# A second layer norm split between ScalarE and VectorE, and one group's third layer made token by token

## The chip, the cores and the metric

The kernel runs on the eight cores of one Trainium2 chip, one program on all of them. Each core has the queries of half a batch entry and the keys of the whole entry, 1024 tokens; core 2b + h has half h of entry b. The cores exchange nothing. The metric is the device time in microseconds (us) of the slowest core, as the median of several runs.

The engines are TensorE (PE, with its weight loads as PEld), VectorE (DVE), ScalarE (ACT), GpSimd (POOL) and SyncE (SP). Each takes its own instructions in the order in which they are written, and waits on semaphores for the others.

## The reference

A feed-forward block with weights of plus and minus one, an attention block whose scores go through sigmoid, tanh and relu before the softmax, and the same feed-forward block again. `layernorm` has no gain and no bias.

```python
def ffn(x):                              # 256 x 512, 512 x 512, 512 x 128, entries +-1
    h = concatenate([x, -x])
    h = 2 * relu(s0 * (h @ w(k0)))
    h = 2 * relu(s1 * (h @ w(k1)))
    return s2 * (h @ w(k2))

def attention(x):
    q, k, v = x @ Wq.T + bq, x @ Wk.T + bk, x @ Wv.T + bv
    qk = q @ k.T
    theta = 0.5 + 0.2 * sigmoid(qk) + 0.15 * tanh(qk) + 0.1 * relu(qk)
    return softmax(theta) @ v @ Wo.T + bo

x = x + 0.5 * ffn(layernorm(x))
x = x + attention(layernorm(x))          # this layernorm is the "second layer norm"
x = x + 0.5 * ffn(layernorm(x))
```

x is 4 x 1024 x 128. Each core gives 512 rows of the result.

## The kernel before

**Groups.** A core's 1024 tokens are eight tiles of 128, taken in pairs: groups 0 to 3 are the four pairs in the first feed-forward block; groups 4 and 5 are the first two pairs again, in the second. Features stand on the partitions through the three layers, so a product has 256 columns, one per token of a group. Every activation is kept as two fp32r parts, high and low (`HI`, `LO`): ACT writes the high part from the bank, DVE writes what is left as the low part (`h1_low`, `h2_low`, `key_low`), and PE multiplies both.

**First block, per group.** PE transposes x, runs `layer_0` (8 products), `layer_1` (32) and `layer_2` (8, into one bank). ACT copies the layer's output to SBUF (`ffn_out`), PE turns it back to tokens (`transpose_ffn`, 2 transposes), and DVE adds it to x (`residual`, 2 instructions, scaled by `token_scale` from POOL's `token_factor`). Groups 4 and 5 differ in one point: the third layer of group 5 is made token by token (`layer_2_by_token`): the activation is the stationary operand and the weights are the moving one, 128 columns, 8 products for each of the 2 tiles, and DVE's `residual_tile` reads the bank, with no copy and no transpose.

**Second layer norm, per group.** DVE takes `statistics` (2 instructions) and `aggregate` (2), POOL raises variance plus epsilon to the power -0.5 (`reciprocal_std`, 2 instructions), and DVE applies it: `normalise`, one tensor_scalar (subtract the mean, multiply by the reciprocal) for each tile. PE then transposes the normalised tiles (`transpose_keys`), ACT writes `key_high` and `key_full`, DVE `key_low`.

**Attention.** `queries` for groups 0 and 1; `scores(h, j)` for key half h and query tile j: 3 products of 512 columns each. Half 0 of the keys is groups 0 and 1, half 1 is groups 2 and 3, so every score with h = 1 needs groups 2 and 3 through the layer norm. ACT takes two tanh of each score, DVE the relu with its row maximum (`relu_max`), and two additions (`add_full`, `shift_add`); PE transposes the sum (`transpose_theta`), ACT takes exp, and PE multiplies with the values (`attend_both`). `values`, the two folds of weights and `attend_both` are fp32: each of their products is written once in the program and stands twice in the trace.

**What sets the order.** Nothing is scheduled at run time. The stream of each engine is written out by hand, wait by wait, in the functions of its block, and the lists ahead of the kernel (`LAYER_1`, `STATISTICS`, ...) tell `nth` at which count of a semaphore an item is done. The tables `..._BANK` give each product one of eight PSUM banks; a bank's next writer waits for its last reader.

The lines of the trace are those of helpers: L948 is every product of `run_steps`, L622 the low parts, L400 the high parts, L633 `residual`, L640 `residual_tile`, L646 `statistics`, L651 `aggregate`, L656 `normalise`, L409 `ffn_out`, L413 `key_high`, L671 `relu_max`, L676 `shift_add`, L681 `add_full`, L984 `transpose_ffn`, L989 `transpose_keys`, L993 `values`, L1009 `transpose_theta`, L1014 `attend_both`.

Of the kernel before, what the change touches and what calls it, by code (L numbers as in the profile page):

```python
# [13 lines left out]
P = 128  # L14
# [31 lines left out]
EXPS = [(0, 1), (0, 0), (1, 0), (1, 1), (0, 2), (1, 2), (0, 3), (1, 3)]
STATISTICS = [(1, 0), (0, 0), (2, 0), (3, 0), (0, 1), (1, 1), (2, 1), (3, 1), (5, 2), (4, 2)]
X_LOW = [0, 1, 2, 3, 4, 5]
FIRST_DVE = [1]
MIDDLE_DVE = [0, 1, 2, 3]  # L50
H1_LOW = [(0, 0), (0, 1), (1, 1), (1, 0), (2, 1), (2, 0), (3, 1), (3, 0), (4, 0), (4, 1), (5, 1), (5, 0)]
AGGREGATES = [(1, 0), (3, 0), (0, 0), (2, 0), (0, 1), (1, 1), (2, 1), (3, 1), (4, 2), (5, 2)]
H2_LOW = [(0, 0), (0, 1), (1, 0), (1, 1), (2, 0), (2, 1), (3, 1), (3, 0), (4, 0), (4, 1), (5, 1), (5, 0)]
RESIDUALS = [0, 1, 2, 3, 4]
NORMALISED_DVE = [0, 1, 2, 3]
KEY_LOW = [0, 1, 2, 3]
QUERY_LOW = [0, 1]
# [22 lines left out]
KEY_BANK = (6, 5, 4, 6)  # L80
VALUE_BANK = (5, 5, 2, 2)
QUERY_BANK = (4, 2)
SCORE_BANK = ((0, 1, 3, 7), (0, 1, 3, 4))
THETA_BANK = ((6, 5, 3, 0), (6, 2, 2, 5))
ATT_BOTH_BANK = (1, 0, 3, 1)
# [7 lines left out]
def macaron_kernel(nc, x, w, b, bo, k0, k1, k2, s, out):  # L93
# [19 lines left out]
    with ExitStack() as ctx:  # L113
# [3 lines left out]
        def sem(name):  # L117
            return ctx.enter_context(nc.semaphore(name))
# [33 lines left out]
        xn = sb("xn", [P, 2 * NJ, D])  # L152

# [74 lines left out]
        normalised_dve = sem("normalised_dve")  # L228
        first_weights_act = sem("first_weights_act")
# [52 lines left out]
        def _(sp):  # L282
# [11 lines left out]
            sp.wait_ge(residual_tile_done, 2)  # L294
# [4 lines left out]
        def _(pool):  # L299
# [1030 lines left out]
```

## Time and profile before

| | us |
|---|---|
| median of 3 runs | 70.71 (70.55 to 70.81) |
| the profiled execution, whole | 70.65 |
| its span on the slowest core (core 6) | 68.5 |
| spans of the eight cores | 67.4 to 68.5 |
| PE busy | 64.2 |
| DVE busy | 51.9 |
| ACT busy | 36.5 |
| POOL busy | 13.9 |

The span is the time from a core's first instruction to its last. The profiled execution took 2.15 us more than the span of its slowest core. The granted clock of TensorE is full in all slices of the page but the last, when PE has ended. Matmuls overlap in the trace (one of 256 columns is shown with 286 ns, though one starts every 118 ns), so the busy share of PE says little; the distance from one start to a later one says what a stretch of products costs.

### The profile page before, as it was taken

What the parts mean: (1) busy time and instruction counts of PE and PEld (TensorE: products, weight loads), DVE (VectorE), ACT (ScalarE), POOL (GpSimd) and SP (SyncE); (2) the same over time, 40 slices, a digit from 0 to 9 for tenths busy, and PEclk for the clock granted to TensorE, in tenths of its full rate; (3) what the DMA queues carried; (4) which work ended last, traced back from release to release, by engine and by line L of the source; (5) the groups of instructions that cost most, each with busy time, mean ns of one, the idle gap of its engine ahead of it and who ended that gap; (6) DMA issues with size and microseconds to landing.
All of it is one profiled execution on the core that took longest, in us unless ns stands there. A gap on an engine that the chain in (4) does not pass through costs nothing.

```text
span 68.5 us, 1362 instructions; the slowest of 8 cores (67.4 to 68.5 us)
## 1 busy us (share of the span) xinstructions
PE 64.2 (94%) x512; PEld 60.6 (89%) x512; DVE 51.9 (76%) x151; ACT 36.5 (53%) x77; POOL 13.9 (20%) x43
## 2 busy tenths in 40 slices
PE   5999999999999999999997988999999999999950
PEld 5958999999999999999984858979999999999940
DVE  0018799999149799999999999999996573754760
ACT  0723707661083653188869659999548323633500
POOL 5400061070700047682050000000000000006510
PEclk9999999999999999999999999999999999999996
DMA  0698600000000000000000000000000000000004
GB/s 0 177 218 195 166 11 10 0 0 0 0 0 0 0 5 0 10 0 0 0 5 0 0 0 0 0 0 10 0 0 0 0 0 0 0 10 0 0 10 143
DMA packets 2248, 1.66 MB, mean 24 GB/s; under 512 B 322, under 2 KB 2114, under 8 KB 2242
## 3 DMA queue, kind: packets, MB, share of 16 engines
q1 hardware_dynamic: 1826, 1.31, 7.9%
q10 hardware_dynamic: 416, 0.26, 1.2%
q8 instruction: 4, 0.07, 0.4%
q14 instruction: 2, 0.02, 0.1%
HBM read 1.31 MB, written 0.26 MB: 23 GB/s over the span
## 4 chain that ended last, share of the span: by engine, by line
PE 67%; DVE 27%; issue 1%; DVEq 0%
PE bank L948 39%; PE bank L1014 11%; PE bank L1009 6%; PE bank L1023 5%; DVE terms L671 5%; DVE h L622 4%; DVE x_sb L633 4%; DVE xn L656 3%; PE bank L916 3%; DVE stats L646 3%; DVE terms L681 3%; DVE key_t L661 2%; PE bank L927 2%; DVE mean_var L651 1%; DVE terms L676 1%
## 5 line engine op out<-in xcount | busy, mean ns | idle before, releaser
L948 PE MATMUL bank<-h,w 128*128 128x256 f32 x232 | 32.2, 286 | 0.0
L948 PEld LDWEIGHTS bank<-h,w 128*128 128x128 f32 x232 | 29.1, 189 | 0.0
L622 DVE SCALAR_TENSOR_TENSOR h<-bank,h 128x512 fp32r<-128x512 f32 x24 | 16.0, 682 | 7.4 <-ACT h L400 7.4
L400 ACT ACTIVATE h<-bank 128x512 fp32r<-128x512 f32 x24 | 13.6, 598 | 11.0 <-PE bank L948 10.7
L1014 PE MATMUL bank<-value,p_t 128*128 128x130 f32 x64 | 8.3, 277 | 0.0
L948 PE MATMUL bank<-xn_t,w 128*128 128x256 f32 x48 | 8.3, 285 | 0.0
L1014 PEld LDWEIGHTS bank<-value,p_t 128*128 128x128 f32 x64 | 7.8, 192 | 0.1
L948 PE MATMUL bank<-key_t,query_t 128*128 128x512 f32 x24 | 7.3, 421 | 0.5 <-ACT key_t L413 0.5
L332 POOL TENSOR_TENSOR token_scale<-mean_var,eps_mhalf 128x2 f32<-128x2 f32 x6 | 1.2, 195 | 32.3 <-DVE mean_var L651 32.3
L948 PEld LDWEIGHTS bank<-xn_t,w 128*128 128x128 f32 x48 | 6.7, 189 | 0.0
L436 ACT ACTIVATE p_t<-bank 128x512 f32<-128x512 f32 x8 | 4.8, 604 | 2.0 <-PE bank L1009 2.0
L676 DVE SCALAR_TENSOR_TENSOR terms<-terms,row_max,tanh_h 128x512 f32<-128x512 f32 x8 | 5.7, 744 | 0.0
L395 ACT ACTIVATE xn_t<-bank 128x256 fp32r<-128x256 f32 x6 | 2.3, 385 | 6.3 <-PE bank L916 6.2
L948 PEld LDWEIGHTS bank<-key_t,query_t 128*128 128x128 f32 x24 | 4.2, 189 | 1.3 <-ACT key_t L413 0.7
L681 DVE SCALAR_TENSOR_TENSOR terms<-tanh_f,terms 128x512 f32<-128x512 f32 x8 | 5.3, 681 | 0.0
L1009 PE MATMUL bank<-ident,terms 128*128 128x128 f32 x32 | 4.8, 275 | 0.5 <-DVE terms L676 0.4
L432 ACT ACTIVATE tanh_f<-bank 128x512 f32<-128x512 f32 x8 | 4.7, 613 | 0.7 <-DVE terms L671 0.7
L428 ACT ACTIVATE tanh_h<-bank 128x512 f32<-128x512 f32 x8 | 4.9, 610 | 0.2
L646 DVE BATCH_NORM_STATS2 stats<-x_sb 128x6 f32<-128x128 f32 x20 | 4.7, 282 | 0.1
L1009 PEld LDWEIGHTS bank<-ident,terms 128*128 128x128 f32 x32 | 3.6, 141 | 1.2 <-ACT value L424 0.8
L1023 PE MATMUL bank<-const-bfloat16-1.0 128*128 128x128 bf16 x32 | 3.7, 307 | 0.8 <-PEq L1318 0.8
L335 POOL TENSOR_TENSOR token_scale<-token_scale,eps_mhalf 128x2 f32<-128x2 f32 x6 | 4.3, 718 | 0.5
(77 smaller groups left out, 73.7 us busy)
## 6 DMA issues: line engine op xcount, KB each, us to landing
k_u<-k_dram ACTq DMA_DIRECT2D x2, 128.0 KB, 3.9
x_sb<-x_dram SPq DMA_DIRECT2D x2, 128.0 KB, 3.1
x_sb<-x_dram SPq DMA_DIRECT2D x1, 256.0 KB, 5.4
w_raw<-w_dram SPq DMA_DIRECT2D x1, 256.0 KB, 5.9
out_dram<-x_sb SPq DMA_DIRECT2D x2, 128.0 KB, 1.7
k_u<-k_dram SPq DMA_DIRECT2D x1, 128.0 KB, 3.7
k_u<-k_dram SPq DMA_DIRECT2D x1, 64.0 KB, 5.2
bo_wide<-bo_dram SPq DMA_DIRECT2D x1, 64.0 KB, 5.0
```

What stands on the lines that cost most here:

```text
L400: nc.scalar.activation(out_ap, z, ACT.Relu).then_inc(done, 1)
L428: nc.scalar.activation(tanh_h[:, h, j, :], score_ps(h, j), ACT.Tanh, scale=0.5).then_inc(tanh_half_done, 1)
L432: nc.scalar.activation(tanh_f[:, h, j, :], score_ps(h, j), ACT.Tanh).then_inc(tanh_full_done, 1)
L436: nc.scalar.activation(p_t[:, h, j, :], theta_ps(h, j), ACT.Exp, scale=K_RELU).then_inc(exps_done, 1)
L622: nc.vector.scalar_tensor_tensor(out_ap, z, 0.0, high.bitcast(F32), ALU.max, ALU.subtract).then_inc(done, 1)
L646: last = nc.vector.bn_stats(stats[:, ln, j, :], x_sb[:, j, :])
L676: nc.vector.scalar_tensor_tensor(terms[:, h, j, :], terms[:, h, j, :], row_max[:, 1, j:j + 1], tanh_h[:, h, j, :], ALU.subtract, ALU.add). ...
L681: nc.vector.scalar_tensor_tensor(terms[:, h, j, :], tanh_f[:, h, j, :], K_TANH / (K_SIGMOID / 2), terms[:, h, j, :], ALU.mult, ALU.add).th ...
L948: last = nc.tensor.matmul(out_ap, lhs, rhs, start=(n == 0 and bool(at & START)), stop=(n == len(made) - 1 and bool(at & DONE)), skip_group ...
L1009: last = nc.tensor.transpose(theta_ps(h, j)[:, cols], terms[:, h, j, cols], ident[:])
L1014: last = nc.tensor.matmul(att_both_ps(j), p_t[:, h, j, t * P:(t + 1) * P], value[:, h * NJ + t, :], start=(t == 0 and bool(at & START)), s ...
L1023: nc.tensor.matmul(bank[b_][:, 0:P], ones, ones, start=True, stop=True)
```

## The change

- ACT applies the second layer norm of groups 0, 1 and 2. It computes the affine form: `negative_mean` (1 instruction, 2 columns), then in `normalise` the shift, minus mean times reciprocal, for each tile (2 instructions of 1 column), a wait for its own two results, and 2 instructions of 128 columns. A new semaphore, `normalised_act`, releases `transpose_keys` of these groups.
- DVE keeps `normalise` of group 3 alone.
- The third layer of group 3 is made token by token, as group 5's was: 16 products of 128 columns in place of 8 of 256, no `ffn_out(3)`, no `transpose_ffn(3)`; `residual_tile` twice in place of `residual(3)`.
- All streams are in a new order, and the banks are given anew.

```diff
-LAYER_2_BY_TOKEN = [(5, 0), (5, 1)]
+LAYER_2_BY_TOKEN = [(3, 0), (3, 1), (5, 0), (5, 1)]
-NORMALISED_DVE = [0, 1, 2, 3]
+NORMALISED_DVE = [3]
+NEGATIVE_MEANS = [0, 1, 2]
+NORMALISED_ACT = [0, 1, 2]
...
+            def negative_mean(g):
+                nc.scalar.activation(neg_mean[:, unit(g)], mean_var[:, 1, unit(g), 0], ACT.Copy,
+                                     scale=-1.0).then_inc(negative_means, 1)
+
+            def normalise(g):
+                k = NORMALISED_ACT.index(g)
+                for j in TILES[g]:
+                    nc.scalar.activation(ln_shift[:, j:j + 1], rstd[:, 1, j:j + 1], ACT.Copy,
+                                         scale=neg_mean[:, j:j + 1]).then_inc(ln_shifts, 1)
+                act.wait_ge(ln_shifts, 2 * (k + 1))
+                for j in TILES[g]:
+                    last = nc.scalar.activation(xn[:, j, :], x_sb[:, j, :], ACT.Identity, bias=ln_shift[:, j:j + 1],
+                                                scale=rstd[:, 1, j:j + 1])
+                last.then_inc(normalised_act, 1)
...
-            pool.wait_ge(aggregates_done, nth(AGGREGATES, 1, 0))
-            token_factor(1)
-            pool.wait_ge(aggregates_done, nth(AGGREGATES, 0, 0))
             token_factor(0)
             pool.wait_ge(aggregates_done, nth(AGGREGATES, 0, 1))
             reciprocal_std(0)
+            token_factor(1)
             token_factor(2)
```

**PE, the third layer of group 3.** `bank_1<-h2,w2` before is `layer_2(3)`, `bank_4` and `bank_2<-key_t,w_query` are `queries`. Before:

```order
L948 MATMUL bank_1<-h2,w2 128x256 [waits h2_high_done]
L948 MATMUL bank_1<-h2,w2 128x256
L934 MATMUL bank_7<-ident,w_raw 128x128
L948 MATMUL bank_1<-h2,w2 128x256 [waits h2_high_done]
L948 MATMUL bank_1<-h2,w2 128x256
L948 MATMUL bank_2<-key_t,w_query 128x256 [waits key_high_done]
L948 MATMUL bank_1<-h2,w2 128x256 [waits h2_low_done]
L948 MATMUL bank_1<-h2,w2 128x256
L948 MATMUL bank_1<-h2,w2 128x256 [waits h2_low_done]
L948 MATMUL bank_1<-h2,w2 128x256
L948 MATMUL bank_2<-key_t,w_query 128x256
L948 MATMUL bank_2<-key_t,w_query 128x256 [waits key_low_done]
```

In the changed kernel:

```order
L1028 MATMUL bank_3<-ident,xn 128x128 [waits normalised_act,residual_done]
L1028 MATMUL bank_3<-ident,xn 128x128
L987 MATMUL bank_2<-w2,h2 128x128 [waits h2_low_done]
L987 MATMUL bank_2<-w2,h2 128x128
L987 MATMUL bank_5<-w2,h2 128x128 x2
L987 MATMUL bank_5<-w2,h2 128x128 [waits h2_high_done]
L987 MATMUL bank_5<-w2,h2 128x128 x3
L987 MATMUL bank_2<-w2,h2 128x128 x2
L987 MATMUL bank_5<-w2,h2 128x128 [waits h2_low_done]
L987 MATMUL bank_5<-w2,h2 128x128
L987 MATMUL bank_2<-w2,h2 128x128 x4
```

The eight products of 256 columns, spread among the queries, have become sixteen of 128 columns behind `transpose_keys(1)`, and the queries of group 1 come behind them.

**ACT, around the normalisation of groups 1 and 2.** `key_t<-bank` is `key_high`, `key_f<-bank` is `key_full`. Before:

```order
L413 ACTIVATE key_t<-bank_6 128x256 [waits keys_ps]
L400 ACTIVATE h2<-bank_3 128x512 [waits z2_ps]
L400 ACTIVATE h2<-bank_0 128x512 [waits z2_ps]
L413 ACTIVATE key_t<-bank_5 128x256 [waits keys_ps]
L388 ACTIVATE wo_t<-bank_7 128x128 [waits wo_ps]
L420 ACTIVATE query_t<-bank_4 128x256
L417 ACTIVATE key_f<-bank_6 128x256
L409 ACTIVATE ffn_t<-bank_1 128x256 [waits y_ps]
```

In the changed kernel:

```order
L419 ACTIVATE key_t<-bank_1 128x256 [waits keys_ps]
L406 ACTIVATE h2<-bank_2 128x512 [waits z2_ps]
L426 ACTIVATE neg_mean<-mean_var 128x2 [waits aggregates_done]
L432 ACTIVATE ln_shift<-rstd,neg_mean 128x1 [waits negative_means,reciprocal_stds]
L432 ACTIVATE ln_shift<-rstd,neg_mean 128x1
L436 ACTIVATE xn<-x_sb,ln_shift,rstd 128x128 [waits ln_shifts]
L436 ACTIVATE xn<-x_sb,ln_shift,rstd 128x128
L406 ACTIVATE h2<-bank_6 128x512 [waits z2_ps]
L423 ACTIVATE key_f<-bank_3 128x256 [waits keys_ps]
L419 ACTIVATE key_t<-bank_3 128x256
L441 ACTIVATE query_t<-bank_0 128x256
```

The normalisation of group 1 stands between the two high parts of group 3's second layer, and waits for POOL; `ffn_out(3)` is gone.

**DVE, between the residual of group 0 and that of group 1.** Before:

```order
L622 SCALAR_TENSOR_TENSOR h2<-bank_2,h2 128x512 [waits h2_high_done]
L651 BN_AGGR mean_var<-stats 128x2 [waits statistics_done]
L651 BN_AGGR mean_var<-stats 128x2
L622 SCALAR_TENSOR_TENSOR h2<-bank_0,h2 128x512 [waits h2_high_done]
L622 SCALAR_TENSOR_TENSOR h1<-bank_5,h1 128x512
L656 TENSOR_SCALAR xn<-x_sb,mean_var,rstd 128x128 [waits reciprocal_stds]
L656 TENSOR_SCALAR xn<-x_sb,mean_var,rstd 128x128
L633 SCALAR_TENSOR_TENSOR x_sb<-bank_1,token_scale,x_sb 128x128 [waits ffn_ps]
```

In the changed kernel:

```order
L683 BN_STATS stats<-x_sb 128x6 [waits residual_done]
L683 BN_STATS stats<-x_sb 128x6
L659 SCALAR_TENSOR_TENSOR h1<-bank_6,h1 128x512 [waits h1_high_done]
L688 BN_AGGR mean_var<-stats 128x2 [waits statistics_done]
L688 BN_AGGR mean_var<-stats 128x2
L683 BN_STATS stats<-x_sb 128x6 x2
L659 SCALAR_TENSOR_TENSOR h2<-bank_7,h2 128x512 [waits h2_high_done]
L659 SCALAR_TENSOR_TENSOR h2<-bank_4,h2 128x512 [waits h2_high_done]
L670 SCALAR_TENSOR_TENSOR x_sb<-bank_7,token_scale,x_sb 128x128 [waits ffn_ps,token_factors]
L670 SCALAR_TENSOR_TENSOR x_sb<-bank_7,token_scale,x_sb 128x128
```

`normalise(0)` is gone from between them; the low part of `h1` stands ahead of the aggregates, and the first statistics of group 3 (`BN_STATS ... x2`) have come in, whose aggregate follows behind that of group 1.

## Rows read from the trace of the kernel before

**Rows 1.** The page, part 1: busy time (share of the span) and instructions of each engine.

```profile
PE 64.2 (94%) x512; PEld 60.6 (89%) x512; DVE 51.9 (76%) x151; ACT 36.5 (53%) x77; POOL 13.9 (20%) x43
```

**Rows 2.** The chain that ended last: start us, us, engine, output, line, count.

```profile
11.99 10.60 PE bank L948 x90
...
22.94 0.62 DVE x_sb L633 x2
...
25.99 0.54 DVE xn L656 x2
...
32.04 0.42 DVE xn L656 x2
...
40.45 0.67 DVE terms L676
...
48.64 0.90 PE bank L1014 x8
...
50.72 0.44 PE bank L1009 x4
...
55.73 9.09 PE bank L948 x78
```

**Rows 3.** Timeline of PE: start us, us, line, operation, count, [idle before, releaser].

```profile
22.43 0.38 PE L984 MATMUL bank<-ident,ffn_t 128*128 128x128 f32 x2
...
32.69 0.38 PE L989 MATMUL bank<-ident,xn 128*128 128x128 f32 x2
...
37.33 2.36 PE L948 MATMUL bank<-key_t,query_t 128*128 128x512 f32 x9 [0.47 <-ACT key_t L413]
39.52 0.60 PE L993 MATMUL bank<-w_val,key_f 128*128 128x128 f32 x4
39.89 0.95 PE L948 MATMUL bank<-key_t,query_t 128*128 128x512 f32 x3
41.26 0.63 PE L1009 MATMUL bank<-ident,terms 128*128 128x128 f32 x4 [0.42 <-DVE terms L676]
...
48.04 0.60 PE L1009 MATMUL bank<-ident,terms 128*128 128x128 f32 x4
...
63.82 1.01 PE L948 MATMUL bank<-w,h 128*128 128x128 f32 x8
64.66 0.41 PE L984 MATMUL bank<-ident,ffn_t 128*128 128x128 f32 x2
```

**Rows 4.** Timeline of DVE, 22 to 29 us.

```profile
23.58 0.49 DVE L646 BATCH_NORM_STATS2 stats<-x_sb 128x6 f32<-128x128 f32 x2
...
24.57 0.24 DVE L651 BATCH_NORM_AGGREGATE mean_var<-stats 128x2 f32<-128x6 f32 x2
...
26.43 0.60 DVE L633 SCALAR_TENSOR_TENSOR x_sb<-bank,token_scale,x_sb 128x128 f32<-128x128 f32 x2
```

**Rows 5.** Timeline of ACT, 30 to 38 us.

```profile
30.98 0.28 ACT L388 ACTIVATE wo_t<-bank 128x128 f32<-128x128 f32 x1
31.16 0.38 ACT L420 ACTIVATE query_t<-bank 128x256 fp32r<-128x256 f32 x1
31.42 0.39 ACT L417 ACTIVATE key_f<-bank 128x256 f32<-128x256 f32 x1
...
33.11 0.38 ACT L413 ACTIVATE key_t<-bank 128x256 fp32r<-128x256 f32 x1 [0.20 <-PE bank L989]
...
36.37 0.59 ACT L428 ACTIVATE tanh_h<-bank 128x512 f32<-128x512 f32 x1
36.89 0.38 ACT L413 ACTIVATE key_t<-bank 128x256 fp32r<-128x256 f32 x1
```

**Rows 6.** Timeline of POOL, 24 to 28 us.

```profile
24.90 0.20 POOL L344 TENSOR_TENSOR rstd<-mean_var,eps_mhalf 128x2 f32<-128x2 f32 x1 [6.21 <-DVE mean_var L651]
...
25.85 0.19 POOL L332 TENSOR_TENSOR token_scale<-mean_var,eps_mhalf 128x2 f32<-128x2 f32 x1
...
26.91 0.29 POOL L338 TENSOR_SCALAR token_scale<-token_scale,ffn_scale 128x2 f32<-128x2 f32 x1
```

More of the change, by code:

```diff
@@ L80 @@
[L80 to L85, printed above, removed]
+W0_BANK = (5, 0)
+S_BANK = 0
+SIGN_BANK = 4
+WO_BANK = 1
+W_QUERY_BANK = 5
+W_VAL_BANK = 4
+X_BANK = (2, 5, 6, 4, 3, 2)
+Z1_BANK = ((1, 2), (5, 0), (6, 4), (6, 2), (3, 0), (3, 7))
+Z2_BANK = ((7, 3), (1, 0), (4, 7), (6, 2), (0, 4), (1, 2))
+Y_BANK = (5, 3, 0, None, 3)
+Y_TILE_BANK = (None, None, None, (5, 2), None, (7, 6))
@@ L724, in _ @@
             weight_sums()
-            aggregate(1, 0)
-            dve.wait_ge(h2_high_done, nth(H2_HIGH, 0, 0))
-            h2_low(0, 0)
+            statistics(1, 0)
             dve.wait_ge(b_in, 16)
@@ new lines, in _ @@
+            layer_0(3, [(1, 0, START)])
+            layer_1(1, [(0, 1, 0, 0)])
+            pe.wait_ge(h2_low_done, nth(H2_LOW, 0, 0))
+            pe.wait_ge(h1_high_done, nth(H1_HIGH, 2, 0))
+            layer_1(2, [(1, 1, 0, START)])
+            layer_1(1, [(1, 2, 1, 0)])
+            pe.wait_ge(last_weights_done, 1)
+            layer_2(0, [(1, 0, START)])
+            layer_0(3, [(1, 1, DONE)])
+            layer_1(1, [(1, 3, 1, 0), (0, 2, 1, 0)])
+            layer_2(0, [(0, 0, 0)])
+            layer_1(1, [(0, 0, 1, 0)])
@@ new lines, in _ @@
+            pe.wait_ge(h1_low_done, nth(H1_LOW, 2, 1))
+            layer_1(2, [(0, 1, 0, START), (1, 3, 1, 0)])
+            layer_1(1, [(1, 0, 0, 0)])
+            layer_1(2, [(1, 2, 0, 0), (1, 3, 0, 0)])
+            layer_1(1, [(0, 3, 0, 0)])
+            layer_2(0, [(1, 1, 0)])
+            layer_1(2, [(1, 1, 1, 0)])
+            layer_1(1, [(1, 0, 1, DONE)])
+            layer_1(2, [(0, 1, 1, 0)])
+            layer_1(1, [(0, 0, 0, 0)])
+            layer_2(0, [(0, 1, DONE)])
+            layer_0(3, [(0, 1, START)])
@@ L1126, in _ @@
-            pe.wait_ge(residual_done, nth(RESIDUALS, 1))
+            layer_1(3, [(1, 1, 1, 0)])
+            pe.wait_ge(h2_low_done, nth(H2_LOW, 2, 0))
+            layer_2(2, [(0, 1, DONE)])
+            pe.wait_ge(normalised_act, nth(NORMALISED_ACT, 0))
+            transpose_keys(0)
+            layer_1(3, [(1, 3, 0, 0), (0, 1, 0, 0), (1, 0, 0, 0), (0, 1, 1, 0), (1, 1, 0, DONE)])
             pe.wait_ge(ffn_out_done, nth(FFN_OUT, 2))
             transpose_ffn(2)
-            layer_1(3, [(0, 3, 1, 0), (0, 0, 1, 0), (1, 1, 0, 0)])
@@ L1148, in _ @@
-            pe.wait_ge(h2_low_done, nth(H2_LOW, 3, 0))
-            layer_2(3, [(0, 1, DONE)])
-            queries(1, [(0, 0, 0)])
-            pe.wait_ge(key_low_done, nth(KEY_LOW, 1))
-            queries(1, [(0, 1, DONE)])
-            pe.wait_ge(key_full_done, nth(KEY_FULL, 0))
-            fold_value()
-            scores(0, 0, [(0, 0, START)])
-            pe.wait_ge(ffn_out_done, nth(FFN_OUT, 3))
-            transpose_ffn(3)
-            pe.wait_ge(normalised_dve, nth(NORMALISED_DVE, 2))
@@ L1159, in _ @@
-            transpose_keys(2)
-            scores(0, 0, [(0, 1, 0), (1, 0, DONE)])
-            pe.wait_ge(value_weights_done, 1)
-            pe.wait_ge(key_full_done, nth(KEY_FULL, 1))
+            pe.wait_ge(residual_done, nth(RESIDUALS, 2))
+            pe.wait_ge(normalised_act, nth(NORMALISED_ACT, 1))
+            transpose_keys(1)
+            pe.wait_ge(h2_low_done, nth(H2_LOW, 3, 1))
+            layer_2_by_token(3, 1, [(1, 0, START)])
+            layer_2_by_token(3, 0, [(1, 0, START)])
@@ new lines, in _ @@
+            pe.wait_ge(query_low_done, nth(QUERY_LOW, 0))
+            scores(0, 1, [(0, 1, START), (1, 0, 0), (0, 0, DONE)])
+            pe.wait_ge(residual_tile_done, nth(RESIDUAL_TILES, 3, 0))
+            scores(0, 0, [(0, 0, START), (1, 0, 0), (0, 1, DONE)])
+            pe.wait_ge(normalised_act, nth(NORMALISED_ACT, 2))
+            transpose_keys(2)
+            pe.wait_ge(query_low_done, nth(QUERY_LOW, 1))
+            scores(0, 3, [(1, 0, START)])
+            scores(0, 2, [(0, 0, START)])
```

573 lines of the change are left out of this document (284 added, 289 removed).

## The prediction

> **What bounds the kernel now.** Read the busy times first: PE is busy for 64.2 of 68.5 us, DVE for 51.9, ACT for 36.5 [rows 1]. Then the chain that ended last. It runs on PE up to 22.6 us, on DVE from `residual(0)` at 22.94 to a `shift_add` at 40.45, and on PE again to the end [rows 2]. So the middle is VectorE's: the second layer norm, the low parts and the first score terms stand there in one unbroken row, and `normalise` is in it three times ahead of the first scores of key half 1, 0.54 us at 25.99 and 0.42 at 32.04 the first and last [rows 2].
>
> But PE has little room beside it. Its prices: a product of 256 columns 10.60 / 90 = 0.118 us, a transpose 0.44 / 4 = 0.11, one of `attend_both` 0.90 / 8 = 0.112 [rows 2]; a score product (39.52 - 37.33) / 9 = 0.243, one by token (64.66 - 63.82) / 8 = 0.105 [rows 3]. From `transpose_ffn(0)` at 22.43 to `transpose_theta(1, 2)` at 48.04 [rows 3] PE has 68 products of 256 columns (8.0), 24 of 512 (5.8), 32 of `attend_both` (3.6), and 57 others of one tile, fp32 ones counted twice (6.3): 23.7 of 25.6 us. The slack is 1.9. The row shows 0.47 of it before the scores of half 1, which wait for `key_high(3)`, and 0.42 before `transpose_theta(0, 1)` [rows 3]. Behind 48 us nothing is idle: 9.09 us for the last 78 products of the chain are 0.117 each [rows 2]. Whatever DVE gives back, PE can turn at most 1.9 us into time.
>
> **The change, part by part.**
>
> *Third layer by token.* Sixteen products at 0.105 (1.68) replace eight at 0.118 (0.94) and two transposes (0.22): PE gets 0.52 us more, in the stretch that has 1.9 to spare. The best that can be had is 1.4 us. The Trainium skill, "TensorE: Matmul & The Clock Gate", section "Back-to-back issue gap", gives about 81 ns for a sustained product of 128 columns and 131 for one of 512. The rows show 105 and 243, so the trace does not agree and the measurement decides; by the page's 81 the sixteen would be 1.30 us, PE would get 0.14, and the time would be near 70.1.
>
> *DVE.* Three of four `normalise` leave it, about 0.5 each: 1.5 us. Against that `statistics(3, 0)` (0.49) and `aggregate(3, 0)` (0.24) [rows 4], done before ahead of 22.9, now stand between `residual(0)` and the scores: 0.73 back. Net 0.75 less.
>
> *ACT.* The trace has no instruction of one column. A 128-column one lasts 0.28 and lets the next start after 0.18; a 256-column one 0.38 and 0.26 [rows 5]. The line through both gives one column some 0.17 and 0.08. Upper bound: no less than the 128-column one, 0.28 and 0.18. Lower bound: nothing, if it hides under its neighbours. I take the line, since the slope over three widths is straight (512 columns start the next after 0.52 [rows 5]). Then, from POOL's result: two shifts 0.08 + 0.17, two tiles 0.18 + 0.28, 0.71 us; by the upper bound 0.92. On DVE it was 0.54. ACT has waits to hide the work itself; what counts is the latency and who is queued behind.
>
> *Order.* `transpose_ffn(0)` has 10 products of 256 columns fewer ahead of it: 22.43 - 1.18 = 21.25. `residual(0)` then waits not for it but for `h2_low(1, 0)` ahead of it on DVE: its last product ends about 0.5 us before the transposes, a high and a low part are 0.6 each, and ACT makes `ffn_out(0)` in between: 22.1, against 22.94. Now POOL: `token_factor(1)` is moved behind `reciprocal_std(0)`. `reciprocal_std` takes 0.95 (24.90 to 25.85) and `token_factor` 1.35 (to the end at 27.20) [rows 6]. `aggregate(0, 1)` ends near 24.0, so POOL is through at 26.4. PE reaches `transpose_ffn(1)` after 40 products of 256 columns and 5 of one tile, at 21.25 + 4.72 + 0.55 = 26.5. So `residual(1)` starts at 26.9, 0.45 later than the 26.43 of before [rows 4], though DVE has been free since 25.5. The first relief is given back here.
>
> **The walk from there.** PE is full, so its position is a count of products, and each wait is compared with it.
> - `transpose_keys(0)`: PE 27.2; ACT's `normalise(0)` is done at 26.3. No wait.
> - `transpose_keys(1)`: 23 products and 6 of one tile later, PE 30.6. `aggregate(1, 1)` ends 1.6 behind 26.9, POOL at 29.5, ACT 0.71 later, 30.2. Margin 0.35.
> - `h2_high(3, 0)` is queued behind it on ACT: 30.3 to 30.9, needed at 31.2; its low part is needed at 31.85 and done at 31.6. Margins 0.3 and 0.25.
> - `transpose_keys(2)`: 2 transposes, 16 products by token, 3 queries and 6 scores behind 30.6: 34.3 (before 32.69 [rows 3]; but half of the scores of half 0 are now ahead of it). `key_high(2)` follows after 0.42, as in 32.69 to 33.11 [rows 3, 5].
> - `key_high(3)`: on ACT `key_high(2)`, two `tanh_full`, `key_full(2)` and a `tanh_half` stand ahead of it: 0.26 + 3 x 0.52 + 0.26 = 2.08 behind 34.72, so 36.8, against 36.89 [rows 5]. Its input is ready: `normalise(3)` on DVE ends near 35.9.
> - The scores of half 1 therefore start at 37.2 to 37.25, against 37.33; PE is idle for some 0.7 us ahead of them, more than the 0.47 of before.
> - From there 13 scores and 12 `values` (0.37 / 4 = 0.09 each, 39.52 to 39.89 [rows 3]) lead to `transpose_theta(0, 1)` at 41.55. Before it stood at 41.26, with a score and two `values` (0.43) still to do. So the gain is 0.1. DVE ends its `shift_add(0, 1)` at 40.9 and is no more the bound there.
> - In the score terms `transpose_theta(0, 0)` waits 0.4 us for `value_out(3)`, which has its bank and stands on ACT behind four others. Then 4 `transpose_theta` and 4 `attend_both` run through: `transpose_theta(1, 2)` at 47.85 against 48.04, 0.15 to 0.2 earlier.
> - The last block has the same products, and its order asks for nothing that comes late: `layer_2(4)` now stands behind all of `layer_1(5)`, 8 products that cover the parts of group 5.
>
> The sum is against the profiled execution's own 70.65: 70.65 - 0.15 = 70.5. That lies 0.2 below the median of 70.71, and within 0.5%, about what a measurement of this kernel can tell from no change (0.35 us).
>
> **The rivals.**
>
> *A: the relief reaches PE.* If my waits are too long (the shifts hide under their neighbours, POOL releases `residual(1)` at 26, ACT's queue ahead of `key_high(3)` is shorter), `key_high(3)` comes when PE does, near 36.6, and the wait for `value_out(3)` goes: 0.7 + 0.4 on top of 0.15 is about 1.2, 69.4; half of it 69.9. For it: DVE has 0.75 us less, PE has 1.9 of slack. Against: ACT's four full-width instructions are counted from a PE position, not from DVE.
>
> *B: the ACT and POOL path becomes the bound; slower.* The place is `normalise(1)` with `h2_high(3, 0)` behind it. POOL, ACT's three waits and two dependent steps have a margin of 0.35 there, and the low part behind them 0.25. If the path from `aggregate(1, 1)` is over 0.35 us longer than walked, each further tenth moves the third layer of group 3, then `residual_tile`, then keys 2 and 3. With the upper bound on all seven instructions and 0.1 us for each of four hand-overs it is 0.7 longer: 0.4 past the margin, the same again at group 2 covered by PE: 70.5 + 0.4 to 0.8, 70.9 to 71.3. The Trainium skill, "ScalarE: Activation LUTs", section "Rules for kernel authors", speaks against the change: it sends additions and multiplications to VectorE, and budgets some 0.3 us for an ACTIVATE with a column as bias, plus 0.83 ns an element. By it, an estimate, a group would take 0.6 + 0.8 us behind POOL, and the time would be near 71.1; the rows' 0.28 for 128 columns stand against the 0.41 it gives, and the rows decide.
>
> *C: the change does not do what it says for time*, PE's 0.52 fully exposed because no wait shrinks: 71.2. It needs the wait for `key_high(3)` to stay at 0.47 and all others; the walk has it otherwise only by tenths, so a part of it is in B's chance.
>
> **Chances and range.** The forecast (70.35 to 71.05) 0.40; A 0.35; B and C together 0.25. Range 69.6 to 71.3: it takes in half of A's bounds and both ends of B. Faster by over 0.5% 0.35, within 0.5% 0.40, slower by over 0.5% 0.25.
>
> **What the profile after would show.** Right, step by step: `transpose_ffn(0)` near 21.3; `residual(1)` near 26.9 with DVE idle for about a microsecond before it, released by POOL or PE; three ACT `normalise` of 0.7 us each and none that PE waits for; PE idle some 0.7 us before `key_high(3)` releases the scores of half 1 at about 37.2; the start of `transpose_theta(1, 2)` at 47.85. Wrong: PE waiting for `xn` from ACT or for `h` in 30 to 32 us (B); the scores of half 1 starting before 36.8 (A); one-column ACT instructions of 0.25 us or more; by-token products above 0.12 us in the middle; any PE wait behind 50 us, where I count none.

## The result, and the profile after

The changed kernel takes 72.02 us (median of 4 runs, 71.82 to 72.1) against 70.76 of the kernel before in the same comparison: 1.0184 times as long, 95% interval 1.0149 to 1.0219. That is slower by 1.3 us, and outside the predicted range of 69.6 to 71.3. Some executions of a kernel are 1 to 2 us slower, with one or a few cores behind the others; the medians are of all runs, the ratios and their intervals leave such runs out. The spans are 68.9 to 69.6 us, against 67.4 to 68.5.

The page after, part 1; it answers to [rows 1]:

```profile
PE 65.0 (93%) x518; PEld 62.0 (89%) x518; DVE 50.2 (72%) x145; ACT 40.3 (58%) x91; POOL 13.9 (20%) x43
```

DVE has 1.7 us less and ACT 3.8 more, as the change says. PE has 0.8 more. The timeline of PE of the slowest core (core 4), which answers to [rows 3]:

```profile
21.56 0.38 PE L1023 MATMUL bank<-ident,ffn_t 128*128 128x128 f32 x2
...
26.89 0.38 PE L1023 MATMUL bank<-ident,ffn_t 128*128 128x128 f32 x2
...
27.59 0.38 PE L1028 MATMUL bank<-ident,xn 128*128 128x128 f32 x2
...
30.66 0.48 PE L987 MATMUL bank<-key_t,w_query 128*128 128x256 f32 x2
31.51 0.41 PE L1028 MATMUL bank<-ident,xn 128*128 128x128 f32 x2 [0.37 <-ACT xn L436]
31.68 1.98 PE L987 MATMUL bank<-w,h 128*128 128x128 f32 x16
33.49 0.57 PE L987 MATMUL bank<-key_t,w_query 128*128 128x256 f32 x3
33.90 1.56 PE L987 MATMUL bank<-key_t,query_t 128*128 128x512 f32 x6
35.29 0.38 PE L1028 MATMUL bank<-ident,xn 128*128 128x128 f32 x2
35.43 1.41 PE L987 MATMUL bank<-key_t,query_t 128*128 128x512 f32 x5
37.05 0.44 PE L1028 MATMUL bank<-ident,xn 128*128 128x128 f32 x2 [0.22 <-DVE xn L693]
...
38.21 2.36 PE L987 MATMUL bank<-key_t,query_t 128*128 128x512 f32 x9 [0.27 <-ACT key_t L419]
...
42.68 0.60 PE L1048 MATMUL bank<-ident,terms 128*128 128x128 f32 x4
43.73 0.63 PE L1048 MATMUL bank<-ident,terms 128*128 128x128 f32 x4 [0.45 <-ACT value L445]
...
49.12 0.60 PE L1048 MATMUL bank<-ident,terms 128*128 128x128 f32 x4
...
59.23 5.92 PE L987 MATMUL bank<-h,w 128*128 128x256 f32 x48
64.99 1.01 PE L987 MATMUL bank<-w,h 128*128 128x128 f32 x8
65.84 0.40 PE L1023 MATMUL bank<-ident,ffn_t 128*128 128x128 f32 x2
```

Four waits are shown, 1.31 us in sum, against 0.47 + 0.42 before [rows 3]: 0.42 more, a third of the loss. A bracket counts from the end of the product before, and products overlap, so PE loses more at each than it shows; the account of the prediction below counts it from start to start. Two rows tell of PE's work. The sixteen short products take (33.49 - 31.68) / 16 = 0.113 us each, not 0.105. And the last 48 products of 256 columns, which both kernels have, take (64.99 - 59.23) / 48 = 0.1200 us each. Before it was (63.82 - 58.16) / 48 = 0.1179 on core 6, whose row is the first here, and (63.01 - 57.57) / 48 = 0.1133 on core 0 (timeline of PE, kernel before; the row at 63.82 stands in [rows 3]):

```profile
58.16 5.82 PE L948 MATMUL bank<-h,w 128*128 128x256 f32 x48
```

```profile
57.57 5.61 PE L948 MATMUL bank<-h,w 128*128 128x256 f32 x48
63.01 1.01 PE L948 MATMUL bank<-w,h 128*128 128x128 f32 x8
```

All eight cores show 0.120 after, and either 0.113 or 0.118 before, though shapes and operands are the same and the granted clock is 1.00 in this stretch on each.

ACT's timeline shows what `normalise(1)` costs there (it answers to [rows 5]), and the groups by line give the means of one instruction:

```profile
29.97 0.48 ACT L432 ACTIVATE ln_shift<-rstd,neg_mean 128x1 f32<-128x1 f32 x2
30.49 0.88 ACT L436 ACTIVATE xn<-x_sb,ln_shift,rstd 128x128 f32<-128x128 f32 x2
31.27 0.58 ACT L406 ACTIVATE h<-bank 128x512 fp32r<-128x512 f32 x1
```

```profile
L436 ACT ACTIVATE xn<-x_sb,ln_shift,rstd 128x128 f32<-128x128 f32 x6 | 2.6, 488 | 0.1
...
L432 ACT ACTIVATE ln_shift<-rstd,neg_mean 128x1 f32<-128x1 f32 x6 | 1.4, 286 | 0.1
...
L426 ACT ACTIVATE neg_mean<-mean_var 128x2 f32<-128x2 f32 x3 | 0.6, 204 | 0.9 <-DVE mean_var L688 0.9
...
L390 ACT ACTIVATE w<-bank,half_sign 128x256 fp32r<-128x256 f32 x1 | 0.5, 474 | 0.3 <-PE bank L966 0.3
L394 ACT ACTIVATE wo_t<-bank 128x128 f32<-128x128 f32 x1 | 0.3, 280 | 0.0
```

From the first shift to the end of the second tile it is 30.49 + 0.88 - 29.97 = 1.40 us, twice the 0.71 walked. The tile instruction of 128 columns lasts 0.49 us, where `wo_out`, of 128 columns too, lasts 0.28; the shift, of one column, lasts 0.29. The tile instruction reads SBUF and not a bank, but that is not what the rows put the difference down to: it takes its scale and its bias each from a column of one value per partition, where `wo_out` has constants. One such column costs 0.08 to 0.09 us: 0.47 against 0.38 for 256 columns that read a bank (`w<-bank,half_sign` against `query_high` [rows 5]), 0.286 against 0.204 for one or two columns that read SBUF (`ln_shift` against `neg_mean`). Two of them on 0.28 give 0.45, an estimate from these rows, which leaves 0.04 for all else.

### The profile page after: what moved, and what is told of

Same layout as the page of the kernel before. It is cut to its first block, busy times and chain, and to the rows that moved or that the text cites. A ratio compares the mean times of both kernels' runs of the same rounds, so it can differ in the third digit from the quotient of the medians.

```text
span 69.6 us, 1383 instructions; the slowest of 8 cores (68.9 to 69.6 us)
## 1 busy us (share of the span) xinstructions
PE 65.0 (93%) x518; PEld 62.0 (89%) x518; DVE 50.2 (72%) x145; ACT 40.3 (58%) x91; POOL 13.9 (20%) x43
## 3 DMA queue, kind: packets, MB, share of 16 engines
q1 hardware_dynamic: 1826, 1.31, 8.0%
HBM read 1.31 MB, written 0.26 MB: 23 GB/s over the span
## 4 chain that ended last, share of the span: by engine, by line
PE 71%; DVE 13%; ACT 9%; issue 1%; POOL 1%; DVEq 0%
PE bank L987 44%; PE bank L1053 10%; PE bank L1062 5%; PE bank L1048 5%; DVE terms L708 5%; DVE terms L718 3%; ACT xn L436 3%; PE bank L955 2%; DVE x_sb L670 2%; ACT tanh_h L449 1%; ACT ln_shift L432 1%; PE bank L966 1%; POOL rstd L354 1%; PE bank L1023 1%; DVE key_t L698 1%
## 5 line engine op out<-in xcount | busy, mean ns | idle before, releaser
L987 PE MATMUL bank<-h,w 128*128 128x256 f32 x224 | 30.8, 286 | 0.0
L987 PEld LDWEIGHTS bank<-h,w 128*128 128x128 f32 x224 | 28.3, 191 | 0.0
```

Source lines behind the costliest of these rows:

```text
L987: last = nc.tensor.matmul(out_ap, lhs, rhs, start=(n == 0 and bool(at & START)), stop=(n == len(made) - 1 and bool(at & DONE)), skip_group ...
```

## Experiments

Two theories stood at the start. *Exposed*: by token and the extra waits lie on a PE that had no slack. *ScalarE*: the 1.40 us of `normalise` are what delays the keys. A third came with the 0.120 us: a fault of *place*, since the two small tensors `neg_mean` and `ln_shift` (32 bytes a partition each) are allocated ahead of `h1` and `h2` and move both by 64 bytes. All times are compared with the kernel before, run beside them on the same chip (medians 70.57 to 70.77).

**Place.** First, after with its two tensors allocated last, and before with 64 unused bytes:

```diff
-        neg_mean = sb("neg_mean", [P, 2 * NJ])      # ahead of h1, h2
-        ln_shift = sb("ln_shift", [P, 2 * NJ])
...
+        neg_mean = sb("neg_mean", [P, 2 * NJ])      # behind rden
+        ln_shift = sb("ln_shift", [P, 2 * NJ])
```

> The changed kernel with its two new small tensors (neg_mean, ln_shift, 32 bytes each) allocated behind all others, so that xn_t, h1, h2, key_t lie at the addresses of the kernel before; nothing else differs. Theory P (place): the 120 ns from one 256-column product to the next, steady on all eight cores of the changed kernel against 113 to 118 before, comes from the 64 bytes by which h1 and h2 moved; here it is 113 to 118 again, some 190 of the products stand in PE-bound stretches, 190 x 2 to 7 ns = 0.4 to 1.2 us, and the time is 70.8 to 71.6 (changed kernel 72.02). Theory L (latency alone): all of the loss is in the wait of transpose_keys(1) for ScalarE, the spacing has nothing to do with the place; 71.9 to 72.1 and the spacing stays at 120.

```diff
         xn = sb("xn", [P, 2 * NJ, D])
+        unused = sb("unused", [P, 16])
```

> The kernel before with one unused tensor of 64 bytes between xn and xn_t: the addresses of the changed kernel, the program of the kernel before. Theory P: 256-column products 120 ns apart on all cores in the full stretches, some 190 x 2 to 7 ns: 71.1 to 71.9 (before 70.71). Theory L: no change, 70.6 to 70.9.

The first took 71.22 us, ratio 1.0071 (1.0039 to 1.0103): 0.8 of the loss is gone, by an edit that changes no instruction. The second took 71.40, ratio 1.0095 (1.0066 to 1.0125). PE's rows of the last 48 products, of the first (core 0) and the second (core 0):

```profile
58.89 5.60 PE L987 MATMUL bank<-h,w 128*128 128x256 f32 x48
64.33 1.01 PE L987 MATMUL bank<-w,h 128*128 128x128 f32 x8
```

```profile
58.48 5.92 PE L949 MATMUL bank<-h,w 128*128 128x256 f32 x48
64.24 1.01 PE L949 MATMUL bank<-w,h 128*128 128x128 f32 x8
```

0.1133 and 0.1200. So the place costs about 0.7 us in the kernel before and 0.8 in the kernel after. Which property of it? Five more runs moved `w0` to `w2` and `h1`, `h2` by hand, by unused tensors as above: both by 64 bytes; both to multiples of 1024; in the kernel after by 64 more; in the kernel before by 32; and the weights as in the second of these with `h1` 64 further.

> The kernel before with 64 unused bytes ahead of the weights, so that weights and activations both stand 64 bytes further; in the padded kernel that took 71.40 us only the activations did. Theory A (the place of the activations alone sets the spacing of the 256-column products): 119.8 ns on all cores, 71.3 to 71.5, ratio 1.010. Rival D (it is the distance of activations and weights): 113 to 118 ns as before, 70.5 to 70.7, ratio 1.000.

> The kernel before with h1 and the third layer's input and all three layers' weights moved up to multiples of 1024 bytes (h1 from 62880 to 63488, w1 from 29408 to 29696). Theory A (the address of the streamed activations within some power of two sets the spacing, and an even address is the best): spacing 113 ns or less on all cores, 70.2 to 70.6. Rival B (the old place was as good as any and every move costs): 118 to 120 ns and 70.9 to 71.4. The row that decides is the mean start-to-start of the 256-column products in the last block on every core.

> The kernel after with 64 more unused bytes behind the two small tensors, so that h1 stands 128 bytes behind its old place and not 64. Theory M (what counts is whether weights and streamed activations stand at the same place within 128 bytes: h1 and w1 modulo 128 are 32 and 96 before, 96 and 32 in the run with all moved by 64, both spaced 113 to 118 ns; 96 and 96, and 0 and 0 in the two slow ones, 119.9): spacing 113 to 118 ns on all cores and 71.1 to 71.4 us. Rival F (the old place itself is what is good, any other is slow): 119.9 ns and 71.9 to 72.1.

> The kernel before with 32 unused bytes ahead of h1: h1 modulo 128 is 64, w1 is 96, so they differ by 32 (mod 128: 96). Theory M2 (only the same place within 128 bytes is slow): 113 to 118 ns, 70.5 to 70.7. Rival E (a distance that is no multiple of 64 is better still): 113 ns on all cores, 70.0 to 70.3. Rival F (or worse): 120 ns or more, 71.3 and up.

> The kernel before with the weights at multiples of 1024 bytes as in the run that took 71.39 us, and h1 64 bytes further than there (modulo 128: 0 and 64). Theory M (the distance modulo 128 decides): 113 to 118 ns on all cores, 70.4 to 70.7. Rival F (moving the weights is what costs): 119.9 ns, 71.3 to 71.5.

| kernel | w1, h1 modulo 128 | apart | last 48 products, each | time | ratio |
|---|---|---|---|---|---|
| before | 96, 32 | 64 | 0.113 or 0.118 | 70.6 to 70.8 | 1 |
| before, both + 64 | 32, 96 | 64 | 0.113 or 0.118 | 70.42 | 0.9962 (0.9934 to 0.999) |
| before, 1024-even, h1 + 64 | 0, 64 | 64 | 0.118 | 70.87 | 1.002 (0.9993 to 1.0047) |
| after, 64 more | 96, 32 | 64 | 0.118 | 71.17 | 1.0068 (1.0042 to 1.0094) |
| before, h1 + 32 | 96, 64 | 32 | 0.1183 | 71.07 | 1.0056 (1.0032 to 1.0079) |
| before, h1 + 64 | 96, 96 | 0 | 0.120 | 71.40 | 1.0095 (1.0066 to 1.0125) |
| before, 1024-even | 0, 0 | 0 | 0.120 | 71.39 | 1.0082 (1.0055 to 1.0109) |
| after | 96, 96 | 0 | 0.120 | 72.02 | 1.0184 (1.0149 to 1.0219) |

PE's rows of three of them: both + 64, 1024-even, and h1 + 32 (slowest core each):

```profile
58.13 5.60 PE L949 MATMUL bank<-h,w 128*128 128x256 f32 x48
63.58 1.01 PE L949 MATMUL bank<-w,h 128*128 128x128 f32 x8
```

```profile
58.72 5.92 PE L950 MATMUL bank<-h,w 128*128 128x256 f32 x48
64.48 1.01 PE L950 MATMUL bank<-w,h 128*128 128x128 f32 x8
```

```profile
58.48 5.84 PE L949 MATMUL bank<-h,w 128*128 128x256 f32 x48
64.16 1.01 PE L949 MATMUL bank<-w,h 128*128 128x128 f32 x8
```

What counts is where the stationary weights and the streamed activations stand to each other, not where either stands: moving both together costs nothing (70.42, a little below the 70.5 to 70.7 written down), moving one by 64 costs 0.6 to 0.8, moving it by 128 costs nothing again. The theory that an evenly placed start is best fell. For 32 bytes neither 113 to 118 ns at the old time nor 113 on all cores came: 0.1183 is a third, uniform value, and 0.4 us by the ratio. The two values for 0 and 64 apart are shown by three kernels and by five (with after at the old places); why 0.113 and 0.118 both occur at 64 apart, core by core, is open. `w0`, `w1` and `w2` stand alike modulo 128, and so do `h1` and `h2`; which of the pairs counts was not tried.

**The parts, in the old and in the new order.** By token alone in the kernel before (here and in the run with both parts the sums of both tiles stand in one bank, and the output is not the reference's; number and form of the instructions are those of by token):

```diff
-            layer_2(3, [(1, 0, START)])
+            layer_2_by_token(3, 0, [(1, 0, START)])
+            layer_2_by_token(3, 1, [(1, 0, START)])
...
-            ffn_out(3)
...
-            transpose_ffn(3)
...
-            residual(3)
+            residual_tile(3, 0)
+            residual_tile(3, 1)
```

> The kernel before with the third layer of group 3 token by token (both tiles in the two halves of bank 1, the sixteen products where the eight stood), without ffn_out(3) and transpose_ffn(3), all else in the order of before. PE gets 0.5 us more between the queries; residual of group 3 waits for no copy and no transposes. If the prediction's price is right and the slack of this stretch takes it: 70.5 to 70.9. If PE has no slack there: 71.0 to 71.3.

ScalarE's normalise alone in the kernel before, with PE's waits changed to match, and both parts:

```diff
-            normalise(0)          # DVE, and so for 1 and 2
...
+            act.wait_ge(aggregates_done, nth(AGGREGATES, 0, 1))
+            negative_mean(0)
+            act.wait_ge(negative_means, nth(NEGATIVE_MEANS, 0))
+            act.wait_ge(reciprocal_stds, nth(RECIPROCAL_STDS, 0))
+            normalise(0)          # ACT, behind ffn_out(1); 1 behind key_high(0); 2 behind query_high(0)
```

> The kernel before with one part alone: ScalarE normalises groups 0, 1 and 2, in the old order of everything else, all old tensors at their places. Theory N (the part is worth nothing: ScalarE needs 1.4 us where VectorE needed 0.5, and VectorE's relief is used up by that): 70.5 to 70.9, ratio 0.998 to 1.005, with PE waiting 0.3 or more for keys 1 or keys 2. Rival P (the part itself costs, as ScalarE's queue delays h2_high(3, 0) and key_high): 71.2 or more, ratio over 1.009. Rival G (it gains, and the loss of the whole change is order and by token): under 70.2, ratio below 0.995.

> The kernel before with both parts and the old order. ScalarE's normalise alone took 73.40 us, by token alone 71.16. If they add up: 73.9 to 74.1. If by token takes the path of group 3 off the loaded ScalarE (as the new order's pair says, -1.07): 72.2 to 73.0. This tells whether the new order is what by token needs, or whether ScalarE's load is.

In the new order, at the old places, the parts were undone by the reverse edits: the third layer of group 3 as before; all four `normalise` on DVE; both.

> The kernel after with h1 and h2 at their old places and the third layer of group 3 made as before (8 products of 256 columns, ACT's copy, two transposes). It takes back the by-token part from a kernel that took 71.22 us (ratio 1.0071). Theory T (sixteen short products are paid in full on PE, because PE is full up to the first theta): 0.5 to 0.6 less, 70.6 to 70.75, ratio 1.000. Rival W (the late places are waits for ScalarE's normalise, which the longer PE row hides): the 0.5 that PE gets back turns into waits for normalise(2), key_high(3) and the copy that is back on ACT's queue: 71.1 to 71.3, and PE waits 0.7 or more ahead of the keys of groups 2 and 3. A third way is that it is faster than the kernel before, by VectorE's three normalise that are gone: under 70.3.

> The kernel after with h1 and h2 at their old places and all four normalise on VectorE (its order and the third layer by token stay); with ScalarE's it took 71.22 us. Theory L (ScalarE's normalise is the loss: 1.40 us behind POOL's result where VectorE takes 0.54, with query_high, key_high and the keys queued behind it; in the old order that part alone cost 2.6 us): 70.5 to 70.9, keys 1 some 0.5 earlier and the scores of key half 1 at most 0.3 later than that. Rival O (VectorE's relief is needed in this order, the two prices cancel; then the loss is the order's): 71.2 to 71.8, with PE waiting for VectorE's query_low and normalise(3) instead.

> The new order alone: as the run with all four normalise on VectorE, and the third layer of group 3 as before (8 products, ACT's copy, two transposes). With it the two parts stand in a square within the new order. If by token is worth what the pair with ScalarE's normalise shows (71.22 with, 72.29 without: a copy and two transposes taken out of the path of group 3), this is about 1 us above the run beside it, 71.5 to 72.3. If by token only matters because ScalarE is loaded, and costs 0.5 on PE as in the old order (71.16 against 70.57), this is 0.2 to 0.6 below it, 70.2 to 70.7.

| us (ratio, 95% interval) | old order | new order |
|---|---|---|
| DVE's normalise, layer as before | 70.6 (1) | 72.38 (1.0238; 1.0207 to 1.0269) |
| DVE's normalise, by token | 71.16 (1.0079; 1.0052 to 1.0106) | 71.67 (1.0134; 1.0105 to 1.0163) |
| ACT's normalise, layer as before | 73.40 (1.036; 1.0304 to 1.0416) | 72.29 (1.0215; 1.0172 to 1.0259) |
| ACT's normalise, by token | 73.46 (1.0395; 1.0361 to 1.043) | 71.22 (1.0071; 1.0039 to 1.0103) |

No part has a price of its own. By token costs 0.56 us in the old order and saves 0.7 or 1.1 in the new one. ScalarE's normalise costs 2.6 us in the old order (2.3 beside by token), and in the new one it costs nothing beside the layer as before (-0.1) and saves 0.45 beside by token. Theory *exposed*, that taking by token back gives its price back, holds for the old order alone: in the new one the layer as before was to be 0.5 faster and is 1.07 slower. Theory *ScalarE* expected 70.5 to 70.9 with DVE's normalise in the new order, and its rival's 71.2 to 71.8 came. Nor do the parts add up in the old order: 73.46 lies between the two answers written down. What is left is the order with its banks, 1.8 us by itself (72.38, just above the 71.5 to 72.3 written down), which only both parts together make nearly good (0.6). This price is that of one arrangement: each part that was put back, and ScalarE's normalise in the old order, stood at one place in its engine's list, and no other place was tried.

The distance from `transpose_ffn(0)` to `transpose_theta(1, 2)` on PE shows the same without the place and without the spread of whole times, as it agrees over the eight cores of a run within 0.1 us. In the old order it is 25.62 us, with by token 26.26, with ScalarE's normalise 28.33, with both 28.51. In the new order 10 products (1.18) more lie in it: 28.71 with neither, 27.79 with by token, 28.55 with ScalarE's normalise, 27.47 with both.

The rows say how. By token in the old order, PE's timeline, core 2:

```profile
22.41 0.38 PE L987 MATMUL bank<-ident,ffn_t 128*128 128x128 f32 x2
...
37.96 2.37 PE L951 MATMUL bank<-key_t,query_t 128*128 128x512 f32 x9 [0.47 <-ACT key_t L416]
...
41.88 0.63 PE L1012 MATMUL bank<-ident,terms 128*128 128x128 f32 x4 [0.41 <-DVE terms L677]
...
48.67 0.60 PE L1012 MATMUL bank<-ident,terms 128*128 128x128 f32 x4
```

19.47 us from `transpose_ffn(0)` to the first theta, against 41.26 - 22.43 = 18.83 [rows 3], and both waits are as long as before: the added products move everything behind them. PE's waiting took in none of them. ScalarE's normalise in the old order, core 1:

```profile
31.25 0.41 PE L1020 MATMUL bank<-ident,xn 128*128 128x128 f32 x2 [0.79 <-ACT xn L437]
34.67 0.49 PE L972 MATMUL bank<-wo_t,w_bias 128*128 128x128 f32 x2 [0.98 <-ACT key_f L424]
```

PE waits 0.79 for `normalise(1)`, and 0.98 for what is queued on ACT behind `normalise(2)`: the mechanism of rival B, at the place it named and at a second one, and 1.77 of the 2.6. And the layer as before in the new order, ACT's normalise, core 5:

```profile
35.78 1.43 PE L987 MATMUL bank<-key_t,query_t 128*128 128x512 f32 x5 [0.70 <-DVE query_t L706]
37.65 0.44 PE L1028 MATMUL bank<-ident,xn 128*128 128x128 f32 x2 [0.43 <-DVE xn L695]
```

There the copy and the transposes hold `residual(3)`, and `query_low(1)` behind it on DVE. By token pays 0.5 us of PE to take them out of that path. With `query_low(1)` ahead of `residual(3)` the layer as before might cost less; that was not tried. Why VectorE's normalise is worse beside by token is only partly seen: its `residual(1)` starts 0.93 us behind the transposes it needs (26.79, 27.72), against 0.50 (26.71, 27.21) with ScalarE's; what holds it there is open.

One earlier run left after as it is and gave only group 1's `normalise` back to DVE.

> The changed kernel, except that VectorE applies the second layer norm of group 1 (as in the kernel before), behind residual(2); ScalarE keeps groups 0 and 2. Theory L: transpose_keys(1) is released at about 30.9 instead of 31.51 on the slowest core, h2_high(3, 0) follows its product directly, and as much of the 0.6 us as the later waits leave comes back: 71.3 to 71.6. Theory P alone: transpose_keys(1) earlier, but the time is lost again further on and stays at 71.8 to 72.1.

It took 71.95, ratio 1.017 (1.012 to 1.022): no change against 1.0184. PE no longer waits for the keys of group 1, and waits 0.44 in place of 0.22 for `normalise(3)` on DVE (core 7):

```profile
37.04 0.44 PE L1025 MATMUL bank<-ident,xn 128*128 128x128 f32 x2 [0.44 <-DVE xn L688]
```

**The waits that are left.** Both start from the kernel with the old places (71.22 us).

```diff
             tanh_half(1, 1)
-            tanh_half(1, 0)
             act.wait_ge(values_ps, nth(VALUES, 3, 1))
             value_out(3)
+            tanh_half(1, 0)
```

> The kernel after with h1 and h2 at their old places (71.22 us), and value_out(3) one place earlier on ScalarE, ahead of tanh_half(1, 0). PE's wait at the second theta transposes was 0.44 us, for value_out(3). Theory C (covered: the next thing on PE's list, the attend of (0, 1), needs exps(0, 1), which ScalarE starts at the same time as before): PE's wait moves from the theta transposes to the attend, 71.0 to 71.25. Rival V (the wait is a cost of its own): 0.35 to 0.45 less, 70.8.

```diff
+            pe.wait_ge(h2_low_done, nth(H2_LOW, 3, 1))
+            layer_2_by_token(3, 1, [(1, 0, START)])
+            layer_2_by_token(3, 0, [(1, 0, START)])
             pe.wait_ge(normalised_act, nth(NORMALISED_ACT, 1))
             transpose_keys(1)
-            pe.wait_ge(h2_low_done, nth(H2_LOW, 3, 1))
-            layer_2_by_token(3, 1, [(1, 0, START)])
-            layer_2_by_token(3, 0, [(1, 0, START)])
```

> As above (71.22 us), with the first four by-token products of group 3 moved ahead of the keys of group 1 on PE, to stand in the 0.38 us that PE waits there for ScalarE's normalise(1). Theory S (VectorE bounds the stretch: it stands for h2_high(3, 0) and then works without a gap to normalise(3), which PE waits for): PE's wait is gone there and comes back further on in the same stretch, the scores of key half 1 start no more than 0.1 earlier, 71.1 to 71.3. Rival W (the wait for ScalarE is a cost): 0.3 to 0.4 less, 70.85.

They took 70.97 (ratio 1.0057, 1.0034 to 1.0081) and 71.28 (1.0087, 1.0055 to 1.0118), against 1.0071: no difference that the intervals can tell. The first one's wait for `value_out(3)` is gone, and one of 0.26 for `exps` stands behind it (core 4):

```profile
43.99 1.16 PE L1053 MATMUL bank<-value,p_t 128*128 128x130 f32 x8 [0.26 <-ACT p_t L457]
```

The second one's wait ahead of the keys of group 1 is gone too, and the one for DVE's `normalise(3)` has grown from 0.21 to 0.30 (core 3):

```profile
21.03 0.38 PE L1023 MATMUL bank<-ident,ffn_t 128*128 128x128 f32 x2
...
30.80 0.44 PE L1028 MATMUL bank<-ident,xn 128*128 128x128 f32 x2
...
36.38 0.44 PE L1028 MATMUL bank<-ident,xn 128*128 128x128 f32 x2 [0.30 <-DVE xn L693]
...
48.46 0.60 PE L1048 MATMUL bank<-ident,terms 128*128 128x128 f32 x4
```

The stretch from `transpose_ffn(0)` to `transpose_theta(1, 2)` is 27.47 in the first, as in the kernel that it starts from, and 27.40 in the second. So taking away the first wait brings nothing, and filling PE's 0.38 for ScalarE's normalise brings 0.07. DVE waits for `h2_high(3, 0)`, which is behind `normalise(1)` on ACT, and then works with hardly a gap to `normalise(3)`, which PE waits for. In the changed kernel (core 4):

```profile
31.88 0.69 DVE L659 SCALAR_TENSOR_TENSOR h<-bank,h 128x512 fp32r<-128x512 f32 x1 [0.43 <-ACT h L406]
```

That this chain bounds the stretch is read from the rows and not shown by a run; `h2_high(3, 0)` ahead of `normalise(1)` would have tested it. Only one run lies below the kernel before: the one with everything 64 bytes further, by 0.4%, with an interval that ends just short of no change. Its products are no closer together, and why it is faster is open.

## Why the prediction was wrong

The means over the eight cores make the account, from the first `layer_0` product to the first by-token product of the last block: before 57.62 us, after at the old places 58.41, after 59.10. So 0.69 is place, and 0.79 is the change itself: 1.48, of which the whole times show 1.3. Most of the 0.79 lies in the middle, between `transpose_ffn(0)` and `transpose_theta(1, 2)`. The kernel before takes 25.62 there (48.04 - 22.43 on core 6 [rows 3]); the changed one at the old places takes 27.47 (core 0: 48.94 - 21.48):

```profile
21.48 0.38 PE L1023 MATMUL bank<-ident,ffn_t 128*128 128x128 f32 x2
...
48.94 0.60 PE L1048 MATMUL bank<-ident,terms 128*128 128x128 f32 x4
```

Less the 1.18 of the products that the new order puts there, it has grown by 0.67. By token adds 16 x 0.113 - 0.94 - 0.22 = 0.65. The prediction's walk had 47.85 - 21.25 = 26.60 for this stretch, 0.87 too little.

- **PE's prices (failed, the largest term).** "A product of 256 columns 0.118" was taken over for a kernel whose activations stand 64 bytes elsewhere. It measured 0.120, and every core has it: 0.7 to 0.8 us. The allocation was in the diff, ahead of `h1`, and was not read as a part of the change.
- **"The slack is 1.9" (failed).** It is a difference of two large numbers, 25.6 and 23.7. A part of it is work that the prices leave out, as a product behind one of another form costs more: three of 256 columns behind the by-token ones take (33.90 - 33.49) / 3 = 0.137 each. The rest is waiting, and it was no slack either: by token alone, in the old order, left both waits as they were and lengthened the stretch from 25.62 to 26.26, by the whole of the added work. In the changed kernel it is the same in sum, 0.67 for 0.65, although the waits lie elsewhere. This is rival C, at 71.2, the time of the changed kernel at the old places (71.22); its chance was set too low. Rival B's range holds that time as well, but in the new order ScalarE's normalise saves time (0.45) and is not what costs.
- **The walk (its waits failed).** Its products are counted right, 70 of 256 columns and 24 of 512 up to the first theta. Its idle time up to there was 0.7, all ahead of the scores of half 1. Counted as the walk counts, from one start to the next less the products at their prices, PE lost 31.51 - 30.66 - 0.24 = 0.61 ahead of `transpose_keys(1)`, 37.05 - 35.43 - 1.22 = 0.40 ahead of `transpose_keys(3)`, and 38.21 - 37.05 - 0.59 = 0.57 ahead of the scores: 1.58. The first of these is where the walk had a margin of 0.35, and ScalarE's part took 0.69 longer than walked.
- **ScalarE's price (mis-sized).** 0.71 us, at most 0.92; measured 1.40. The line through three widths was of instructions with constants as scale and bias, where the shift has a column as scale and the tile instruction one as scale and one as bias; and only the durations lie on a line: the distance to the next start grows by 0.08 from 128 to 256 columns and by 0.26 from 256 to 512, where a line has 0.16. The Trainium skill, "ScalarE: Activation LUTs", section "Rules for kernel authors", gave 0.6 + 0.8 by its figures, an estimate, and the trace agrees: 1.40. What it costs in time is another matter: two of rival B's signs are there (PE's wait for `xn` at 31.51, one-column instructions of 0.286), but filling that wait brought 0.07.
- **By-token products.** 0.105 forecast; 0.113 in the middle, 0.106 in the last block ((65.84 - 64.99) / 8). It adds 0.13 to the 0.52.
- **The chain of before (misread, without effect).** `normalise` is in it four times ahead of the scores of half 1, not three: the last is that of group 3, 0.52 us at 35.84, which stays on DVE.
- **DVE's relief and POOL's order (right).** `residual(1)` at 27.39 behind 1.44 us of idle time, with `transpose_ffn(1)` 5.33 behind the first (5.25 walked). The relief is worth 0.45 beside by token in the new order, by the square.
- **The two late waits (right in place).** 0.45 for `value_out(3)` (0.4 walked), and one ahead of the scores of half 1. No PE wait behind 50 us.
- **Rival A (wrong).** Nothing reached PE.

## What to carry to other kernels

Before counting a wait as slack, ask what it hangs on: here the critical engine's waits took in nothing of the work that was added ahead of them. Check a list of prices against the stretch that it was read from; what is left over can be work that the prices miss. When a walk is closed against a trace, count idle time in the same way on both sides, from start to start or by the brackets. Read the allocations in a diff as part of the change: a small tensor ahead of the operands that are multiplied with each other can cost as much as the edit it serves, and moving it to the end costs nothing.

## What the runs showed of the hardware

- The spacing of fp32r products of 256 columns depends on where weights and streamed activations stand to each other in SBUF: 0.120 us where both are at the same place modulo 128 bytes, 0.1183 where they are 32 apart, 0.118 or 0.113 where they are 64 apart. Products of 512 columns stayed at about 0.233 ((35.29 - 33.90) / 6 = 0.232) and the attends at 0.112 to 0.113 in all.
- An ACT instruction of 128 columns with scale and bias per partition takes 0.49 us and the next starts after 0.39 (0.88 for two); with constants 0.28. One of one column with a scale per partition takes 0.29, one of two columns with a constant 0.20. A scale per partition adds 0.08 to 0.09 in the pairs of rows that differ by one; that a bias per partition adds as much is an estimate from the 0.49.
